# A graph tensor product: GpSimd also sums the third component's products, and W2 is contracted over two chunks

## The diff under test

GpSimd's `add_products` takes the component as well, and two more additions a block put the third component's chunks onto the sums, behind the block's last scatter. TensorE waits for four additions a block and runs W2 over the two summed chunks alone, two matmuls a block in place of four.

```diff
-ADD_AT = {2: 0, 3: 1}
+ADDS = {2: ((1, 0),), 3: ((1, 1),), 4: ((2, 0), (2, 1))}
+ADDS_PER_BLOCK = 4
...
-            def add_products(k, q, h):
-
-                wait(s_prod, k * STEPS + EV1 + 1)
+            def add_products(k, q, i3, h):
+
+                wait(s_prod, k * STEPS + EV[i3] + 1)
+                if i3 == 2:
+                    wait(s_vsum, k * ADDS_PER_BLOCK + h + 1)
                 to = prod[:, q, FIRST[EV0] + h, :]
-                pool.tensor_tensor(to, to, prod[:, q, FIRST[EV1] + h, :], ALU.add).then_inc(s_vsum, 1)
+                pool.tensor_tensor(to, to, prod[:, q, FIRST[EV[i3]] + h, :], ALU.add).then_inc(s_vsum, 1)
...
-                for t in range(G):
-                    if with_gather:
+                for t in range(G + 1):
+                    if with_gather and t < G:
                         gather(k + 2, q, t)
-                    if with_products and t in ADD_AT:
-                        add_products(k, q, ADD_AT[t])
-                    if after(k, 2):
+                    if with_products and t in ADDS:
+                        for i3, h in ADDS[t]:
+                            add_products(k, q, i3, h)
+                    if after(k, 2) and t < G:
                         scatter(k - 2, q, t)
...
-                    pe.wait_ge(s_vsum, (k + 1) * 2)
-                    for i3 in (0, 2):
-                        for h in range(2):
-                            mm(tp_s[h], w2c[:, h, :], pr[:, FIRST[EV[i3]] + h, :], start=False, stop=False)
+                    pe.wait_ge(s_vsum, (k + 1) * ADDS_PER_BLOCK)
+                    for h in range(2):
+                        mm(tp_s[h], w2c[:, h, :], pr[:, FIRST[EV0] + h, :], start=False, stop=False)
```

## The computation

```python
s1 = jnp.einsum('ea,eb,abc->ec', xs, es, W1)
s2 = jnp.einsum('eai,ebi,abc->ec', xv, ev, W2)
out_s = (s1 + s2) * inv_sqrt2
v1 = jnp.einsum('ea,ebi,abc->eci', xs, ev, W3)
v2 = jnp.einsum('eai,eb,abc->eci', xv, es, W4)
out_v = (v1 + v2) * inv_sqrt2
messages = tp @ Wm + bm
agg = jax.ops.segment_sum(messages, row, num_segments=N_NODES)
upd = jnp.concatenate([node_features, agg], axis=-1) @ Wu + bu
```

## The kernel as it stood

| | |
|---|---|
| median of 3 runs | 2065.1 us |
| the profiled execution | 2065.36 us, span 2063.6 us |
| TensorE busy | 1994.5 us (97%) |
| VectorE busy | 1774.0 us (86%) |
| ScalarE busy | 1195.9 us (58%) |
| GpSimd busy | 1464.4 us (71%) |
| chain that ended last | PE 84%, ACT 10%, issue 3% |
| GpSimd additions L480 | 196, 253.5 us, 1293 ns each |
| W2 matmuls L916 | 784 records, 189.8 us |

### Profiler output for the unedited kernel

How to read it: one execution, slowest core, us unless ns; L and a number is a source line. 1 busy time by engine, 2 the same in 40 slices (tenths; PEclk the granted TensorE clock), 3 DMA queues, 4 the chain that set the end, 5 groups by cost and what they waited for, 6 DMA issues and landing times.

```text
span 2063.6 us, 41829 instructions
## 1 busy us (share of the span) xinstructions
PE 1994.5 (97%) x11478; PEld 1076.3 (52%) x11478; DVE 1774.0 (86%) x3374; ACT 1195.9 (58%) x2455; POOL 1464.4 (71%) x1588
## 2 busy tenths in 40 slices
PE   6999999699999999999999999999999999999995
PEld 5888888444444444444444444444444444444442
DVE  8999999488888888898888888888888888888883
ACT  4777777455555555555555555555555555555551
POOL 4555555358777777778777777787777777777774
PEclk9999999799999999999999999999999999999998
DMA  4999999435444444444444444444444444444442
GB/s 167 349 351 317 319 317 309 151 80 100 93 92 92 92 92 93 95 96 95 95 94 92 92 92 93 92 97 94 94 97 93 92 92 91 93 95 96 94 91 24
DMA packets 187289, 267.92 MB, mean 130 GB/s; under 512 B 39046, under 2 KB 124562, under 8 KB 187260
## 3 DMA queue, kind: packets, MB, share of 16 engines
q1 hardware_dynamic: 111770, 203.22, 31.9%
q0 software_dynamic: 75264, 64.28, 21.7%
q10 hardware_dynamic: 226, 0.10, 0.0%
HBM read 82.80 MB, written 107.58 MB: 92 GB/s over the span
## 4 chain that ended last, share of the span: by engine, by line
PE 84%; ACT 10%; issue 3%; DVE 1%; DMA 1%; POOL 0%; ACTq 0%; SPq 0%; POOLq 0%; DVEq 0%
PE ps L897 10%; PE ps L922 10%; PE ps L924 9%; PE ps L916 9%; PE ps L912 9%; PE ps L887 8%; PE ps L936 6%; PE ps L937 5%; PE ps L939 3%; PE ps L833 3%; ACT prod L527 3%; PE ps L942 3%; PE ps L940 3%; ACT htb L536 3%; PE ps L835 2%
## 5 line engine op out<-in xcount | busy, mean ns | idle before, releaser
L462 POOL DMA_INDIRECT out_rows<-dd_s,row_slot x392 | 624.7, 1594 | 164.0 <-issue 101.4
L452 POOL DMA_INDIRECT hg<-h_dram,dst_slot x392 | 388.2, 990 | 249.3 <-issue 125.6
L767 DVE TENSOR_TENSOR prod<-operand,ps 128x2560 f32<-128x2560 f32 x196 | 552.0, 2816 | 10.1
L771 DVE TENSOR_TENSOR prod<-operand,ps 128x1024 f32<-128x1024 f32 x294 | 357.1, 1215 | 133.8 <-PE ps L897 133.6
L775 DVE TENSOR_TENSOR prod<-operand,ps 128x1024 f32<-128x1024 f32 x294 | 356.6, 1213 | 0.0
L606 ACT ACTIVATE tp<-ps 128x512 f32<-128x512 f32 x196 | 106.4, 594 | 407.3 <-PE ps L924 407.3
L897 PE MATMUL ps<-et,rep 112*128 112x512 bf16 x882 | 291.1, 384 | 6.3 <-DVE prod L767 3.9
L480 POOL TENSOR_TENSOR prod<-prod 128x512 f32<-128x512 f32 x196 | 253.5, 1293 | 6.3 <-DVE prod L775 2.7
L589 ACT ACTIVATE operand<-ht_raw 32x512 f32<-32x512 f32 x392 | 245.9, 627 | 5.9
L580 ACT ACTIVATE operand<-ps 32x512 f32<-32x512 f32 x392 | 230.1, 587 | 7.1 <-PE ps L885 3.7
L897 PEld LDWEIGHTS ps<-et,rep 112*128 112x128 bf16 x882 | 78.5, 98 | 280.5 <-issue 146.2
(11 more groups left out here) (116 smaller groups left out, 2983.4 us busy)
## 6 DMA issues: line engine op xcount, KB each, us to landing
operand<-ht_raw SPq DMA_DIRECT2D x1176, 64.0 KB
h_dram<-prod SPq DMA_DIRECT2D x49, 640.0 KB, 5.3
out_rows<-prod SPq DMA_DIRECT2D x49, 640.0 KB, 3.6
prod<-in_x SPq DMA_DIRECT2D x27, 640.0 KB, 6.8
prod<-in_x SPq DMA_DIRECT2D x22, 560.0 KB, 5.0
et_dram<-et_w SPq DMA_DIRECT2D x49, 224.0 KB, 5.4
et<-et_dram SPq DMA_DIRECT2D x98, 112.0 KB
hg<-h_dram,dst_slot POOLq DMA_INDIRECT x392
```

Source lines behind the costliest of these rows:

```text
L452: pool.indirect_dma_start(out=hg[:, q, t, :], out_offset=None, in_=h_dram, in_offset=bass.IndirectOffsetOnAxis(ap=dst_slot[:, q, t:t + 1], ...
L462: pool.indirect_dma_start(out=out, out_offset=bass.IndirectOffsetOnAxis(ap=row_slot[:, q, t:t + 1], axis=0), in_=dd_s[:, q, t, :], in_offs ...
L767: last = v.tensor_tensor(prod[:, q, f:f + 5, :], op[:, XS:XS + 5, :], banks[:, 0:1, :].to_broadcast([P, 5, W]), ALU.mult)
L771: v.tensor_tensor(prod[:, q, f:f + 2, :], op[:, XV + i3:XV + i3 + 1, :].to_broadcast([P, 2, W]), banks, ALU.mult)
```

## Expected

GpSimd's in-order list was taken as the limit, 17.6 us a block against 16.63: about 1.0 us more over 98 blocks, plus 0.05 us for issue, 2065 + 98 = 2163 us, range 2140 to 2215.

## On the chip

The edit cost 7.0% of the run time.

The kernel with the change takes 2205.9 us (median of 4) against 2065.1 us. The ratio is 1.070, 95% interval 1.064 to 1.076: slower by 141 us, inside the predicted range and 43 us above the predicted time.

A forecast was written before the change was run, and what follows sets the result against it.

The forecast's parts named there:

- GpSimd's in-order list: Message-passing stage: GpSimd's gathers, scatters and additions, run in order, take 17.6 us a block and become the limit.
- critical gap: GpSimd's idle time ahead of a block's first gather, 1.49 us, smaller than the 2.6 us of additions added.
- sum of start-to-start distances: GpSimd's block: 13.2 us first gather to last scatter, then scatter, two additions and gap, 17.6 us in all.
- were that all: If removing two of four W2 contractions a block were the only effect, the time would be near 1975 us.
- the way to the other side: GpSimd's gaps shrink or its spans overstate, its list fits TensorE's 15.7 us: near 1980 us; faster by over 0.2%: 0.07.
- The pair of products: VectorE products, called second-component, whose recurrence from 1209.86 to 1226.49 gave the 16.63 us block in message passing.
- 0.97 us for the longer block: Message-passing block growth, 17.6 less 16.63, given as about 1.0 us a block, 95 us over 98 blocks.
- 0.05 us for issue: Allowance for issuing the new waits in the message-passing stage, 0.05 us, added to the block's growth.
- Products of the third component: Waiting for them is not the limit: they end at 1212.2, well before GpSimd's new additions can start.

## Review

### Why the prediction was right or wrong

**The main cause, predicted.** The prediction said that GpSimd's in-order list would set the pace: 17.6 us a block by the shortest distances between its instructions before, against 16.63 us of TensorE. In the kernel after, an undisturbed block lasts 17.50 us, GpSimd has no gap over 0.30 us in it, and TensorE waits 1.6 us for the sums (1.8 were predicted; 17.6 less the 15.7 us left for TensorE makes 1.9). With the two additions kept but writing chunks that nobody reads, W2 over four chunks and TensorE waiting for the early sums alone, the kernel still took 2180 us, 115 us over the 2065 us of before. In the undisturbed blocks of a kernel in which TensorE's wait is filled the list takes the same 17.5 us. So most of the loss comes from 2.6 us of work put onto an engine that had 1.5 us of idle time in its critical gap, and not from where in the list the additions stand.

**Why the method worked.** GpSimd was busy 71% of the span before. By that share, 2.6 us more a block would fit (12.9 + 2.6 = 15.5 of 16.6). The sum of start-to-start distances counts the 0.17 to 0.30 us between instructions too, about 2 us a block, and they don't shrink: they are the same in the full list.

**The size, too small by 43 us.** The prediction gave 2163 us and the kernel takes 2206. The term that was mis-sized is the block: 17.65 us by the prediction, 17.50 us in undisturbed blocks but 18.06 on average. The step that failed was to take TensorE's wait as free of consequences. After waits of 2.3 to 2.9 us TensorE's next matmul groups often ran near half clock (1.98 us for 1.08), which made VectorE late; two of its small operations then met GpSimd's additions (1.0 and 1.3 us for 0.16), and GpSimd itself had to wait, so that the next wait was long again. With zero-weight matmuls filling 0.9 us of TensorE's wait, the granted clock stayed at 1.00, the pairs of long blocks were gone, and the kernel took 2162.5 us. That this is the predicted time within 1 us is in part luck: the undisturbed block is 0.1 us shorter than predicted, and gaps of 0.8 to 1.0 us in 13 of 85 blocks, which the prediction did not have, bring the mean to 17.64. The page "TensorE: Matmul & The Clock Gate" of the Trainium skill, section "Part 1: The HAM clock gate", says that the half rate is the default and activity releases it; the granted clocks of 0.97 without and 1.00 with the filling agree.

**What the matmuls saved are worth, too large.** The prediction put the half that is removed at 0.93 us a block, 90 us in all, "were that all". The group did shrink by 0.86 us. But with the matmuls saved and no new addition made, the kernel took 2038 us, 27 us below before: GpSimd then waits 1.4 us in each block for its own scatters to land and can't follow below 16.3 us. The same error is in the way to the other side: 1980 us had not been in reach, even with a GpSimd list that fitted.

**Small slips.** The pair of products from which the prediction read its 16.63 us belongs to the third component, not to the second; the distance is the same. And 0.97 us for the longer block with 0.05 us for issue make 100 us over 98 blocks, not 98, so 2165 us.

**Products of the third component.** The prediction said that they are not the limit, as they end before the additions can start. That holds in undisturbed blocks; in a quarter of all blocks (21 of 83) GpSimd did wait for them, 0.9 us each time.

**Claims of mine that fell.** I expected that with two gathers fewer, a list 2.5 us shorter, TensorE would set the pace and the saved matmuls would pay. It took 2257 us: the additions then coincided with VectorE's small operations in most blocks and cost VectorE 3.0 us a block, and GpSimd waited 1.5 us a block for its scatters. And I expected that with one new addition a block and W2 over three chunks the kernel would take 2025 to 2065 us. It took 2089: three W2 matmuls took as long as four, and although GpSimd's list (16.3 us) was then shorter than TensorE's work (16.6), the sums still came late by 0.27 us a block on average. GpSimd's length is the limit of the kernel after; it isn't the only price of additions on GpSimd.

**What stays open.** Gaps of 0.8 to 1.0 us on GpSimd start most of the runs of long blocks, and the profile gives only "issue" for them. Those ahead of a block's third scatter come in every ninth block, and in the kernel before in the same blocks. Part of such a gap is a wait that the program asks for, until the two scatters before have landed: the third scatter otherwise starts 0.84 us after their last landing, in each ninth block 1.73 us after. Where the additional 0.9 us come from is not shown. Nor is it settled how much of the 43 us comes from the half clock and how much from the blocked operations. With the cast on ScalarE alone the kernel took 2192.6 us, not clearly less than 2206, and had 16 long blocks in a row without a blocked operation, so the half clock alone can keep them going.

### What to carry to other kernels

Before work is moved to a side engine, add up its list for one turn of the loop from start-to-start distances, gaps included, and compare that with the turn of the engine that sets the pace; its busy share hides the gaps. When that sum says that TensorE will wait, look at what the wait brings with it: a wait of 2.8 us in every second block cost clock here as well as time, and filling it with harmless matmuls may be faster than leaving it empty. And before work is taken away from the engine that sets the pace, find the next limit, here GpSimd's wait for its own scatters, since that caps the gain.

### What the runs showed of the hardware

- A VectorE operation on 128x4 elements can last as long as a GpSimd instruction: the cast took 1.32 us beside an addition of 1.28 us, and 0.16 us without. With two gathers fewer, the shift averaged 1.94 us.
- With VectorE's cast moved to ScalarE and its shift undisturbed (0.16 us), long blocks still followed each other for 300 us, each second one with a W1 group of 1.98 us for 1.08 behind a wait of 2.8 us or more.
- Adding two matmuls of zeros to each block made the kernel 43 us faster (2205.9 to 2162.5 us), as TensorE kept its full clock.
- A lone matmul of 64 columns saved nothing against a pair: three W2 matmuls took 1.86 us, where their inputs came in time, four had taken 1.87, and two took 1.01.
- An accumulating scatter that waits for earlier ones started 0.84 us after their last landing, and 1.73 us after in every ninth block, in the kernel before as in the one after.
